# One-core hybrid block: the end of attention and the start of the second mixture-of-experts stage, in another order on TensorE and VectorE

## The edit

At n == UNITS, TensorE runs two of the four shared products of chunk 0 (parts 0 and 2) ahead of the last unit's projection, and the other two behind it. VectorE no longer computes the first half's slots between the division and the addition to x; it does so after the statistics of chunk 3, ahead of chunk 3's norm, where the first half's row numbers stood. The row numbers go behind that norm, ahead of the route of chunks 2 and 3. TensorE takes the logits of chunk 2 before it turns chunk 3, and issues the shared products out of chunk 0 behind the counts of the second half instead of ahead of them. VectorE forms chunk 0's product for them behind the route, not ahead of it, and then the second half's places; the addition of the result to x comes behind the places. No operation is added or taken away.

```diff
-        def shared_in(pe, k, c):
+        def shared_in(pe, k, c, parts=(0, 2, 1, 3)):
             front_done(pe, k, "h", 2 * c)
-            for n in (0, 2, 1, 3):
+            for n in parts:
                 pe.matmul(bank[2 + n][:, :], shared_up[:, n * P:n * P + P], turned_rows(k, c),
                           start=True, stop=True).then_inc(t["shared"], 1)
...
                 front_turn(pe, k, 2)
+                front_logits(pe, k, 2)
                 front_turn(pe, k, 3)
-                front_logits(pe, k, 2)
                 front_logits(pe, k, 3)
+            count_tokens(pe, k, 1)
+            if k == 1:
                 shared_out(pe, k, 0)
-            count_tokens(pe, k, 1)
             shared_in(pe, k, late)
             keep_clock(5)
             done(pe, "slot_col", 1)
...
                 row_ids(dve, k)
-                first_rows(dve, chain, k)
+                first_slots(dve, chain, k)
             c = STEPS - 1
             dve.wait_ge(ln_rstd, LN_F[k] + STEPS)
...
             ins.then_inc(t["xn_last"], 1)
             if k == 1:
+                first_rows(dve, chain, k)
+                route(dve, chain, k, 2, 2)
                 product_shared(dve, k, 0)
-                route(dve, chain, k, 2, 2)
+                second_places(dve, chain, k)
...
             add_shared(dve, k, late - 1)
-            second_places(dve, chain, k)
+            if k == 0:
+                second_places(dve, chain, k)
             product_shared(dve, k, late)
...
                     project_out(n - 1)
+                    pe.wait_ge(h["y_out"], UNITS)
+                    shared_in(pe, 1, 0, (0, 2))
                 else:
                     project_out(n - 1)
-                    pe.wait_ge(h["y_out"], UNITS)
-                    shared_in(pe, 1, 0)
+                    shared_in(pe, 1, 0, (1, 3))
...
-                if n == UNITS:
-                    first_slots(dve, chain, 1)
```

## The program it belongs to

```python
def ffn(x):                                   # runs twice; k == 1 is the second time
    x = x.reshape(-1, 128)                    # 2048 tokens, four chunks of 512 here
    shared_out = (silu(x @ shared_gate) * (x @ shared_up)) @ shared_down
    logits = x @ gate_w                       # 32 experts
    topk_ids, topk_val = argmax(logits), max(logits)
    xs = x * sigmoid(topk_val)[:, None]
    order = argsort(topk_ids)                 # tokens sorted by expert, in slots of rows
    d = grouped_swiglu(xs[order], tokens_per_expert)
    return shared_out + d[argsort(order)]

x = x + attn_a(layernorm(x))
x = x + ffn(layernorm(x))
x = x + attn_b(layernorm(x))                  # 16 heads in pairs, two batches: 16 units
x = x + ffn(layernorm(x))
```

## Baseline

| | before |
|---|---|
| time, median of 3 runs | 572.65 us |
| the profiled execution, its own time / span | 577.82 us / 576.0 us |
| busy, share of the span: PE / DVE / ACT / POOL | 90% / 74% / 50% / 44% |
| mean granted clock of TensorE | 0.964 |
| chain that ended last: PE / DVE / issue | 70% / 19% / 5% |
| attention's last step and the front behind it | about 464 to 516 us of the span |

### Its profile

The page is one execution under the profiler, slowest core; times in us unless marked ns, Lnnn a source line. Parts: engine busy times, 40 slices in busy tenths (PEclk is TensorE's granted clock), DMA queues, the critical chain, the costliest instruction groups (busy, mean ns, idle before and its releaser), DMA issues.

```text
span 576.0 us, 16589 instructions
## 1 busy us (share of the span) xinstructions
PE 520.7 (90%) x6436; PEld 313.8 (54%) x6436; DVE 424.8 (74%) x979; ACT 290.2 (50%) x624; POOL 251.3 (44%) x294
## 2 busy tenths in 40 slices
PE   6889988888899988999999999999999788899991
PEld 3323223355454544777767777777766566454440
DVE  3396779988546766878898888998898987437762
ACT  3633344364157854656555555556544325138870
POOL 2457675746504554253334443333222446503543
PEclk9999899997999998999999999999999987979997
DMA  6898910001348862100000000000000001437964
GB/s 177 340 423 223 111 2 1 1 0 34 123 135 245 275 198 64 30 9 19 18 20 21 21 20 21 21 21 22 19 21 7 8 1 38 140 98 214 274 211 130
DMA packets 45326, 54.11 MB, mean 94 GB/s; under 512 B 10880, under 2 KB 36416, under 8 KB 44224
## 3 DMA queue, kind: packets, MB, share of 16 engines
q1 hardware_dynamic: 42688, 47.78, 28.2%
q0 software_dynamic: 2560, 5.26, 2.6%
HBM read 43.55 MB, written 9.48 MB: 92 GB/s over the span
## 4 chain that ended last, share of the span: by engine, by line
PE 70%; DVE 19%; issue 5%; ACT 2%; DMA 1%; POOL 0%; another core or an unknown queue 0%; DVEq 0%; POOLq 0%; ACTq 0%; SPq 0%
PE psum L1242 8%; PE psum L1735 7%; PE psum L1717 7%; PE psum L1808 5%; PE psum L1787 4%; PE psum L1261 4%; PE psum L1249 4%; PE psum L1147 4%; PE psum L1156 4%; PE psum L1756 3%; DVE arena L760 2%; PE psum L1185 2%; DVE arena L754 2%; PE psum L277 2%; PE psum L278 2%
## 5 line engine op out<-in xcount | busy, mean ns | idle before, releaser
L2184 POOL TENSOR_TENSOR arena<-arena 128x512 f32<-128x512 f32 x32 | 40.9, 1301 | 110.5 <-issue 99.0
L1482 POOL DMA_INDIRECT y_tok<-arena,to x48 | 47.9, 999 | 78.6 <-ACT arena L1311 61.4
L1902 ACT ACTIVATE arena<-psum 128x512 f32<-128x512 f32 x64 | 38.1, 597 | 47.3 <-PE psum L1717 44.3
L1717 PE MATMUL psum<-arena 128*128 128x512 f32 x128 | 59.2, 605 | 0.7 <-ACT arena L1885 0.7
L1242 PE MATMUL psum<-arena 128*32 128x512 f32 x288 | 50.9, 605 | 0.0
L1242 PE MATMUL psum<-experts,arena 128*32 x96 | 50.2, 605 | 0.0
L660 POOL TENSOR_TENSOR arena<-arena 128x512 f32<-128x512 f32 x32 | 37.1, 1177 | 27.9 <-DVE arena L760 17.5
L1735 PE MATMUL psum<-arena 128*128 128x128 f32 x384 | 47.5, 278 | 0.8 <-ACT arena L1907 0.8
L1735 PEld LDWEIGHTS psum<-arena 128*128 128x128 f32 x384 | 45.2, 192 | 1.8 <-ACT arena L1907 1.8
L2121 POOL TENSOR_TENSOR arena<-arena 128x256 f32<-128x256 f32 (+4 forms) x75 | 33.3, 445 | 26.2 <-ACT arena L1921 19.2
L1382 DVE COPY arena<-psum 128x256 f32<-128x256 f32 x48 | 20.4, 425 | 29.7 <-PE psum L1249 27.6
(11 more groups left out here) (240 smaller groups left out, 1214.5 us busy)
## 6 DMA issues: line engine op xcount, KB each, us to landing
arena<-in_experts SPq DMA_DIRECT2D x48, 384.0 KB
experts<-in_experts SPq DMA_DIRECT2D x8, 1536.0 KB, 17.4
arena<-sorted_x SPq DMA_DIRECT2D x48, 64.5 KB
sorted_x<-zeros SPq DMA_DIRECT2D x2, 1536.0 KB, 12.5
arena<-in_w_qkv SPq DMA_DIRECT2D x16, 192.0 KB
arena<-y_tok SPq DMA_DIRECT2D x8, 256.0 KB, 3.0
x_tok<-in_x SPq DMA_DIRECT2D x4, 256.0 KB, 4.3
arena<-in_w_out SPq DMA_DIRECT2D x16, 64.0 KB, 1.8
```

The costliest lines, as they stand in the source:

```text
L1482: pool.indirect_dma_start(out=y_tok, out_offset=bass.IndirectOffsetOnAxis(ap=f_to[:, s:s + 1], axis=0), in_=f_gy[s % 4], in_offset=None).t ...
L1717: pe.matmul(ring("in", n, j)[:, :], b_w[n % 2][:, which * P:which * P + P], x, start=True, stop=True)\
L1902: act.activation((b_q, b_k)[which][:, part * CHUNK:part * CHUNK + CHUNK], src, ACT.Copy, scale=(D_B ** -0.5, 1.0)[which]).then_inc(h["drai ...
L2184: pool.tensor_tensor(b_yn[:, part], b_y[:, part], b_rec[:, part], ALU.mult).then_inc(h["normed"], 1)
```

## Forecast, written ahead of the run

VectorE bounds the stretch between attention and experts until the route is done, then TensorE. Route 1.1 us earlier, yet next products out 3.5 us later at half clock, 1.8 at full; 2.6 taken: 575.2 us, range 571.5 to 578.2.

## Timing with the edit

Change in run time: +0.49%.

| | before | changed |
|---|---|---|
| time, median of 32 runs each | 572.51 us | 575.34 us |
| ratio to before, 95% interval | | 1.0049 [1.0029, 1.0070] |
| profiled execution, its own time / span | 577.82 / 576.0 us | 574.01 / 572.2 us |

The change makes the kernel 0.49% slower, 2.8 us (1.7 to 4.0). Each kernel has one trace, so a difference of some tenths of a us between two stretches can be that of two executions.

A forecast was written before the change was run, and what follows sets the result against it.

The forecast's parts named there:

- The products' own terms: TensorE from the second half's counts to the next products out: 1.3 + 3.8 + 8.5 us, against 8.9 us before.
- The clock of the moved matmuls: 16 shared products out of chunk 0: 3.76 us at half clock, delay 3.5 us; 2.05 at full, delay 1.8 us.
- VectorE's part ahead of the norm: With the slots moved away, VectorE's additions, statistics and chunk 3's norm come about 1.3 us earlier.
- the logits and the route would end 1.1 us earlier: Chunk 2's logits no longer wait for chunk 3's turn, so counts come at 484.4 instead of 485.54.
- Nearly all of the delay would reach the end: Behind the delay lies TensorE's chain of shared products and experts; 2.6 us taken between 3.5 and 1.8.
- The rival: ScalarE and VectorE's stall beside weight loads goes, 5 us fall away, about 570 us; faster by over 0.3% given 0.17.

## Looking back

### Why the prediction was right

The forecast was 575.2 us, slower, and 575.34 us was measured. The main cause of the loss is what it named: TensorE's 16 matmuls for the shared products out of chunk 0, which before filled TensorE's wait for the route, now lie behind the route and the counts, ahead of all that TensorE must do before it turns the slot column. From counts to turn TensorE took 13.39 us instead of 8.61. Moved alone in the kernel before, with VectorE's product, they cost 0.81% (0.54 to 1.08), 4.6 us; moved back alone in the changed kernel, they took it to 0.9990 of before. The mechanism was right; that the sum met the time so closely is in part luck.

- *The products' own terms: 1.3 us wait for VectorE's product, 3.8 us for the matmuls, 8.5 us behind them, 13.6 in all against 8.9.* Right, to 0.1 us: from the counts at 481.39 the products start at 482.71, take 3.78, and the next products out start at 495.09, 13.70 us after the counts.
- *The clock of the moved matmuls: 3.8 us at half, 2.05 at full.* The forecast left it open and took the mean. They ran at half clock (3.78 us). The granted clock was 0.50 from 474 to 486 us: TensorE had idled 2.95 us, then had sparse work, then a gap of 3.3 us. With four matmuls that nothing reads put into that last gap, the clock was 1.00 when the moved products came, they took 2.05 us, and the kernel was at 1.0004 [0.9979, 1.0029] of before instead of 1.0049. The Trainium skill, in "TensorE: Matmul & The Clock Gate", section "What's actually happening", states that an idle array is granted 1.2 GHz and a busy one 2.4 GHz; both levels are in these traces.
- *VectorE's part ahead of the norm would be 1.3 us shorter.* Right: chunk 3's norm starts 1.4 us earlier, counted from GpSimd's last multiplies.
- *So the logits and the route would end 1.1 us earlier.* Likely too much. The early parts are the slots and the logits in their new places and two shared products ahead of the projection. With them, and without a fill ahead of the counts, four traces have the counts at 17.83, 18.42, 18.43 and 18.47 us; three with the old order have them at 18.43, 18.88 and 19.11. The means are 0.5 us apart, and two traces with the same code up to there differ by 0.6. TensorE does chunk 2's eight logits first, so chunk 3's turn waits for them and not for the norm. They took 1.31 us in the changed kernel and 1.92 in the other three, where the clock had fallen about 1 us sooner; the turn came at 10.86 and at 11.41 us, against 11.66 before.
- *Nearly all of the delay would reach the end; 2.6 us, between 3.5 at half clock and 1.8 at full.* Here errors cancel. The half clock came, for which the forecast's own working gives 3.5 us. The turn of the slot column was 4.2 us later in the trace (31.22 against 27.04), or 3.3 us counted from ScalarE's last copy of y, and 2.8 us (1.7 to 4.0) were measured at the end. Moved alone the products made the turn 5.6 us later (32.61) and cost 4.6 us.
- *The rival, that the stall beside the weight loads would go and the time be 570 us.* The time did not come out so. In the changed kernel's trace TensorE's 3.08 us idle of before is gone and the 16 matmuls there took 2.05 us instead of 3.78; from slot turn to experts it was 16.64 us instead of 22.55. But that execution of before was 5.3 us over its median, and the other seven traces have 16.4 to 20.0 us. So the 22.55 us were most likely of that execution and not of the kernel, and there was little to win.

What stays open is how much of the later turn is lost on the way to the end. With the products moved back, the turn came at 26.82 us and the first expert matmul at 43.90; in the changed kernel at 31.22 and 47.86, that is 4.4 and 4.0 us later, for a difference of 3.4 us in time. From the first expert matmul to the end of the span all eight traces take 59.3 to 60.8 us, with no order by kernel. The four kernels that turn the slot column late have 16.4 to 18.3 us from there to the experts, the four that turn it early 17.1 to 22.6, so a late turn may hide a part of the stall; but that is one trace each, and the ranges overlap.

The filler of ten matmuls ahead of the slot column has a part in the loss. In the kernel before it stands where TensorE would else wait for VectorE: taken out, TensorE idled 3.5 us, the next 16 matmuls took 3.79 us instead of 2.05, and the kernel was at 1.0036 [1.0009, 1.0063]. In the changed kernel the moved products fill that wait already, and the filler's 4.3 us come on top: taken out, the turn came 4.6 us earlier, though the time was only 1.1 us less (1.0030 [1.0005, 1.0056]), within noise. So without the filler the old and the new order differ by nothing that can be seen within about 2 us of noise; the 2.8 us are the price of having both the products and the filler ahead of the turn.

### What to carry to other kernels

Work that an engine does in a wait costs nothing as long as it stands in front of the instruction that ends the wait. Put behind it, it costs what the engine has no slack for. Before moving such work, look which of two engines reaches their meeting point last: here VectorE was 1.2 us ahead of TensorE, so TensorE work put behind the counts went onto the path. And look at the filler again: with it taken out of both kernels TensorE had slack there, and the same move cost nothing that could be seen. A gain on one engine is only as large as the slack of the next: VectorE's 1.4 us became about 0.5 us at the counts, because TensorE had been given logits just where it had to answer.

### What the runs showed of the hardware

VectorE's slots (the first half's, by the scan and the small operations behind it) cost less in their new place. The scan took 0.68 us instead of 1.33, and the small op behind it (128x32) 0.19 instead of 1.10:

```profile
468.97 1.10 DVE L1090 TENSOR_SCALAR arena<-arena 128x32 f32<-128x32 f32 x1
```

```profile
471.47 0.19 DVE L1090 TENSOR_SCALAR arena<-arena 128x32 f32<-128x32 f32 x1
```

The first line is of before, beside GpSimd's pair of multiplies, which took 2.92 us there and 2.51 without the slots beside it. The Trainium skill, in "GPSIMD Engine Reference", section "1. Specifications", states that GpSimd shares its SBUF interfaces with VectorE and contends with instructions that have two SBUF inputs; the scan is one, and the trace agrees with 0.65 us on it. The small operation, 0.9 us longer beside the pair, reads one tile only; the section also names a perf mode with two ports, but the trace does not show the mode of an instruction. The three traces with the slots beside the pair have 2.91 or 2.92 us for it, the five others 2.51 to 2.53. No run here moved the slots alone.

Behind the slot turn, while expert weights were loaded, engines waited for something that the profile can't name (remote): before, VectorE for 3.5 us and ScalarE for 3.0; in the changed kernel, VectorE for 4.45 us. VectorE's wait ended 9.8 and 5.4 us behind the slot turn. The traces of the changed kernel with the products moved back and of the kernel before without filler have no such wait. No run tried what it is.
